# Four lanes of summing gathers instead of two, counts dealt over half pairs, dense stages moved

## The diff under test

Blocks 2 and 3 are summed by their transfers too, one after the other, in a lane of four slots beside the batches: four gathers after every third batch. The lanes of blocks 0 and 1 have four slots instead of six, so three slot groups are free from the start, and the batches begin with block 4: 288 adds instead of 336. Of them 44, 44 and 64 are placed in passes 1 to 3 (before: 48, 48, 72), the rest, 136 instead of 168, in the logits stage, one a step. Each pair of a pass is split in halves, with quads counted ahead of each half. The dense stages of groups 1, 2 and 3 and the loads of their rows are moved up. Left out below are the constants' uses in other waits and the scales of the first logits.

```diff
--- before.py
+++ after.py
@@ -24,7 +24,8 @@
 SLOT = 2
 GROUPS = 7
 LANES = 2
-LANE = 6
+LANE = 4
+SUMMED = 4
 NORM = 14
 NORM_CHUNKS = 7
 ROWS = 4
@@ -38,12 +39,14 @@
 
-PIECES_PASS = {0: (7, 8, 9, 10, 11, 12, 13, 14, 15, 16, 17, 18), 1: (28, 29, 30, 31, 37, 38, 39, 40, 41, 42, 43, 44)}
-PIECES_LOGITS = {2: (76, 78, 80, 82, 84, 85, 86, 87, 89, 91, 93, 95),
-                 3: (112, 114, 116, 118, 177, 178, 179, 180, 182, 184, 186, 188)}
-
-MIX_PASS, SUM_PASS, LOW_PASS = {0: 20, 1: 46}, {0: 23}, {0: 24}
-MIX_LOGITS, SUM_LOGITS, LOW_LOGITS = {2: 97, 3: 190}, {1: 0, 2: 101, 3: 193}, {1: 1, 2: 103, 3: 195}
+PIECES_PASS = {0: (7, 8, 9, 10, 11, 12, 13, 14, 15, 16, 17, 18), 1: (27, 28, 29, 30, 31, 32, 33, 34, 35, 36, 37, 38)}
+PIECES_LOGITS = {2: (58, 60, 62, 64, 66, 67, 68, 69, 71, 73, 75, 77),
+                 3: (102, 104, 106, 108, 150, 151, 152, 153, 155, 157, 159, 161)}
+
+MIX_PASS, SUM_PASS, LOW_PASS = {0: 20, 1: 40}, {0: 23, 1: 43}, {0: 24, 1: 44}
+MIX_LOGITS, SUM_LOGITS, LOW_LOGITS = {2: 79, 3: 163}, {2: 84, 3: 166}, {2: 86, 3: 168}
+
+ADDS_PASS = (0, 44, 88, 152)
 
 
 class Plan:
@@ -68,8 +71,9 @@
 
         self.place_batches()
 
-    def quads_by(self, i):
-        return max(0, min(self.quads, (i - 2) * self.quads // 45))
+    def quads_by(self, i, half=1):
+
+        return max(0, min(self.quads, (2 * i + half - 5) * self.quads // 90))
 
     def units_by(self, i):
         return min(self.units, self.quads_by(i + 1) // 2 + 1)
@@ -79,13 +83,15 @@
 
-        self.batches = [(b, r) for b in range(LANES, self.blocks) for r in range(self.rounds)]
+
+        self.batches = [(b, r) for b in range(SUMMED, self.blocks) for r in range(self.rounds)]
         self.adds = [(b, r) for b, r in self.batches if r > 0]
         self.last_add = {b: k for k, (b, r) in enumerate(self.adds) if r == self.rounds - 1}
-        self.logits_add = 7 * (self.rounds - 1)
         self.group_of, self.freed_by, self.landed, self.mid_until = {}, {}, {}, 0
-        free = deque([(GROUPS - 1, None), (GROUPS, ("low",))])
-        free += [(group, ("ret", group // 3)) for group in range(GROUPS - 1)]
+        lane = LANE // SLOT
+        free = deque((group, None) for group in range(LANES * lane, GROUPS))
+        free.append((GROUPS, ("low",)))
+        free += [(group, ("lane", 1)) for group in range(lane, LANES * lane)]
         late = deque()
         uses = [0] * (GROUPS + 4)
         done = 0
@@ -93,11 +99,13 @@
             while not free:
                 b, r = self.adds[done]
                 group = self.group_of[b, r]
-                if group == GROUPS and done >= self.logits_add:
+                if group == GROUPS and done >= ADDS_PASS[3]:
                     self.mid_until = done + 1
                 else:
                     free.append((group, ("add", done)))
-                if done == self.logits_add:
+                if done == ADDS_PASS[2] + 4:
+                    free += [(group, ("lane", SUMMED - 1)) for group in range(lane)]
+                if done == ADDS_PASS[3]:
                     free += [(GROUPS + 1 + a, ("cvt",)) for a in range(3)]
                 if late and done >= late[0][0]:
                     free.append(late.popleft()[1])
...
@@ -278,18 +288,24 @@
             return sum(1 for q in range(NP, p + 1) if q % RING == p % RING)
 
         def wait_ret_stored(eng, block):
-            eng.wait_ge(ret_stored[block % 2], 16 * (block // 2 + 1))
+            if block < SUMMED:
+                eng.wait_ge(lane_stored[block], 16)
+            else:
+                eng.wait_ge(ret_stored[block % 2], 16 * ((block - SUMMED) // 2 + 1))
+
+        def lane_landed(block, a):
+
+            turns = 1 if block < LANES else block - LANES + 2
+            return 16 * turns * len(range(a, K, LANE))
 
         def adds_by_pass(g, i):
 
             if g <= 0:
                 return 0
-            if g < 3:
-                return (g - 1) * 48 + min(48, (i + 1) * 48 // 46)
-            return 96 + (min(48, (i + 1) * 48 // 32) if i < 32 else 48 + min(24, (i - 31) * 24 // 16))
+            return ADDS_PASS[g - 1] + min(ADDS_PASS[g] - ADDS_PASS[g - 1], (i + 1) * (ADDS_PASS[g] - ADDS_PASS[g - 1]) // 47)
 
         def adds_by_block(n):
-            return min(len(pl.adds), 168 + max(0, n - 3))
+            return min(len(pl.adds), ADDS_PASS[NG - 1] + max(0, n - 3))
 
         parts = emb_parts.rearrange("p (c t h) -> p c t h", t=2, h=H)
         table = emb.rearrange("p (c h) -> p c h", h=H)
...
@@ -434,9 +450,25 @@
                         .then_inc(gather_in[group], 16)
 
             def store_ret(block):
-                total = gathered[:, block * LANE] if block < LANES else slots[pl.group_of[block, 0]][:, 0]
-                pool.wait_ge(ret_made, block + 1)
-                pool.dma_start(ret_dram[:, block], total).then_inc(ret_stored[block % 2], 16)
+                pool.wait_ge(ret_made, block - SUMMED + 1)
+                pool.dma_start(ret_dram[:, block], slots[pl.group_of[block, 0]][:, 0]).then_inc(ret_stored[block % 2], 16)
+
+            def store_lane(block):
+                pool.wait_ge(lane_made, block + 1)
+                pool.dma_start(ret_dram[:, block], gathered[:, block % LANES * LANE if block < LANES else 0])\
+                    .then_inc(lane_stored[block], 16)
+
+            def gather_lane(block, turn):
+
+                lane = block if block < LANES else 0
+                for n in range(turn * LANE, min(turn * LANE + LANE, K)):
+                    a = n % LANE
+                    to, landed = gathered[:, lane * LANE + a], sum_in[lane][a]
+                    if turn == 0:
+                        pool.indirect_dma_start(to, None, source, column(block, n)).then_inc(landed, 16)
+                    else:
+                        pool.wait_ge(landed, lane_landed(block, a) - 16 * len(range(a, K, LANE)) + 16 * turn)
+                        pool.indirect_dma_start(to, None, source, column(block, n), compute_op=ALU.add).then_inc(landed, 16)
 
             pool.iota(columns_i, [[1, P]], base=0, channel_multiplier=0)
             pool.iota(last_row_i, [[0, 1]], base=0, channel_multiplier=1)
@@ -449,20 +481,17 @@
             pool.drain().then_inc(consts_made, 1)
 
             pool.wait_ge(ret_rows_made, 1)
-            for first in range(0, K, LANE):
-                if first > 0:
-                    pool.wait_ge(hots_made, 13 * first // LANE)
+            turns = -(-K // LANE)
+            for turn in range(turns):
+                if turn > 0:
+                    pool.wait_ge(hots_made, 9 * turn)
                 for block in range(LANES):
-                    for n in range(first, min(first + LANE, K)):
-                        to, landed = gathered[:, block * LANE + n % LANE], sum_in[block][n % LANE]
-                        if first == 0:
-                            pool.indirect_dma_start(to, None, source, column(block, n)).then_inc(landed, 16)
-                        else:
-                            pool.wait_ge(landed, 16 * (n // LANE))
-                            pool.indirect_dma_start(to, None, source, column(block, n), compute_op=ALU.add)\
-                                .then_inc(landed, 16)
+                    gather_lane(block, turn)
+            pool.wait_ge(ret_rows_made, 2)
+
             def load_ret(g):
 
+                assert stored >= 4 * g + 4
                 for block in range(4 * g, 4 * g + 4):
                     wait_ret_stored(pool, block)
                 if g == 0:
@@ -471,21 +500,33 @@
                     pool.wait_ge(dense_made, 12 * (g - 1) + 8)
                 pool.dma_start(ret_raw, ret_dram[:, 4 * g:4 * g + 4]).then_inc(raw_in, 16)
 
-
-
-            load_after = {(6, 8): 0, (8, 14): 1, (12, 14): 2}
-            pool.wait_ge(ret_rows_made, 2)
-            stored = 0
-            for block, r in pl.batches:
-                if (block, r) in load_after:
-                    load_ret(load_after[block, r])
+            stored = SUMMED
+            for index, (block, r) in enumerate(pl.batches):
+                if index == 4:
+                    store_lane(0)
+                    store_lane(1)
+                for turn in range(turns):
+                    if index == 6 + 3 * turn:
+                        if turn == 0:
+                            wait_ret_stored(pool, 0)
+                        gather_lane(2, turn)
+                    if index == 58 + 3 * turn:
+                        if turn == 0:
+                            wait_ret_stored(pool, 2)
+                        gather_lane(3, turn)
+                if index == 56:
+                    store_lane(2)
+                if index == 100:
+                    store_lane(3)
+                if index == 102:
+                    load_ret(0)
+                if index == 126:
+                    load_ret(1)
+                if index == 214:
+                    load_ret(2)
                 event = pl.freed_by[block, r]
-                if event is not None and event[0] == "ret":
```

(65 more changed lines are left out.)

## The computation

```python
mask = (sequence_ids != 0)[..., None]                  # 2048 x 200 ids; out of range is clamped
gathered = item_embeddings[jnp.clip(sequence_ids - 1, 0)]   # table 12500 x 512, float32
seq_emb = jnp.where(mask, gathered, 0.0)
denom = jnp.maximum(mask.sum(axis=1), 1)
pooled = seq_emb.sum(axis=1) / denom
user_rep = pooled @ W_rec.T + b_rec
retrieved = item_embeddings[retrieved_indices].mean(axis=1) # 2048 x 50 rows
concat = jnp.concatenate([user_rep, retrieved], axis=1)
gate = jax.nn.sigmoid(concat @ gate_W.T + gate_b)
fused = gate * user_rep + (1.0 - gate) * retrieved
logits = fused @ proj_W.T + proj_b                     # 2048 x 12500
```

## The kernel as it stood

| | |
|---|---|
| time, median of 3 runs | 2374.57 us (2369.43 to 2377.15) |
| profiled execution, time and span | 2378.23 us, 2376.5 us |
| TensorE matmul busy | 2162.3 us (91%) |
| VectorE busy | 1547.4 us (65%) |
| GpSimd busy | 1127.6 us (47%) |
| ScalarE busy | 705.7 us (30%) |
| chain that ended last, by engine | PE 47%, POOL 19%, DVE 18%, issue 6% |

### Its profile

The page is one execution under the profiler, slowest core; times in us unless marked ns, Lnnn a source line. Parts: engine busy times, 40 slices in busy tenths (PEclk is TensorE's granted clock), DMA queues, the critical chain, the costliest instruction groups (busy, mean ns, idle before and its releaser), DMA issues.

```text
span 2376.5 us, 31268 instructions
## 1 busy us (share of the span) xinstructions
PE 2162.3 (91%) x12548; PEld 1097.1 (46%) x12548; DVE 1547.4 (65%) x1750; ACT 705.7 (30%) x947; POOL 1127.6 (47%) x830
## 2 busy tenths in 40 slices
PE   5669999899899999998998886899879999999999
PEld 4545555455555554443443343344334444444444
DVE  8998889788878884443677664678662544434443
ACT  6856665344444442232211111121111100000000
POOL 5754620766556657677288876588830000000000
PEclk9769999999999999999999998999989999999999
DMA  8989985777676779798488887598962555455553
GB/s 307 334 176 284 295 268 207 255 240 238 213 228 221 235 224 369 231 342 270 164 292 276 295 306 245 175 311 291 303 224 78 168 165 162 160 166 169 169 161 120
DMA packets 199055, 554.77 MB, mean 233 GB/s; under 512 B 20992, under 2 KB 104192, under 8 KB 195584
## 3 DMA queue, kind: packets, MB, share of 16 engines
q1 hardware_dynamic: 127424, 334.62, 40.7%
q0 software_dynamic: 71488, 218.16, 31.0%
HBM read 416.21 MB, written 136.48 MB: 233 GB/s over the span
## 4 chain that ended last, share of the span: by engine, by line
PE 47%; POOL 19%; DVE 18%; issue 6%; DVEq 4%; DMA 3%; ACT 2%; another core or an unknown queue 0%; SPq 0%; POOLq 0%; ACTq 0%
PE pooled_ps L983 20%; POOL gathered L433 14%; PE pooled_ps L910 13%; DVE row_hots L527 5%; PE count_ps L983 5%; POOL counts L433 5%; PE count_ps L938 5%; DVE keys L529 4%; DVEq L570 3%; PE count_ps L893 3%; DVE gathered L571 3%; ACT counts L747 2%; DMA mid<-emb 1%; DVE ring L534 1%; DMA row_hots<-ret_dram 1%
## 5 line engine op out<-in xcount | busy, mean ns | idle before, releaser
L433 POOL DMA_INDIRECT gathered<-emb,ret_rows x556 | 736.1, 1324 | 350.6 <-issue 157.8
L910 PE MATMUL pooled_ps<-mid,ring 128*128 128x512 f16 x3136 | 717.1, 384 | 16.1 <-DVE ring L534 7.0
L910 PEld LDWEIGHTS pooled_ps<-mid,ring 128*128 128x128 f16 x3136 | 303.2, 99 | 369.1 <-issue 44.6
L983 PE MATMUL pooled_ps<-counts,keys 128*128 128x500 f16 x1920 | 439.3, 386 | 34.0 <-DVE ring L714 13.4
L714 DVE SCALAR_TENSOR_TENSOR ring<-pooled_ps,out_scale,counts 128x500 f32<-128x500 f32 x320 | 235.2, 736 | 336.3 <-PE pooled_ps L983 331.2
L983 PE MATMUL pooled_ps<-counts,mid 128*128 128x500 f16 x1920 | 411.8, 374 | 0.0
L527 DVE TENSOR_TENSOR row_hots<-pair_columns,keys 128x2048 f16<-128x2048 f16 x256 | 312.9, 1222 | 81.3 <-PE count_ps L893 59.5
L893 PE MATMUL count_ps<-keys,row_hots 128*128 128x98 f16 x4096 | 270.6, 227 | 88.7 <-DVE keys L529 71.7
L983 PEld LDWEIGHTS pooled_ps<-counts,keys 128*128 128x128 f16 x1920 | 190.3, 101 | 270.9 <-issue 47.6
L571 DVE TENSOR_TENSOR gathered<-gathered 128x1024 f32<-128x1024 f32 x186 | 228.0, 1226 | 126.2 <-DMA gathered<-emb,ret_rows 91.2
L893 PEld LDWEIGHTS count_ps<-keys,row_hots 128*128 128x128 f16 x4096 | 241.7, 108 | 142.0 <-DVE keys L529 90.1
(11 more groups left out here) (101 smaller groups left out, 1078.5 us busy)
## 6 DMA issues: line engine op xcount, KB each, us to landing
logits<-ring SPq DMA_DIRECT2D x100, 1000.0 KB
ring<-emb_parts SPq DMA_DIRECT2D x147, 512.0 KB
counts<-proj_t SPq DMA_DIRECT2D x50, 1000.0 KB
counts<-emb SPq DMA_DIRECT2D x14, 1792.0 KB, 12.1
mid<-emb SPq DMA_DIRECT2D x49, 512.0 KB
emb_parts<-ring SPq DMA_DIRECT2D x49, 512.0 KB
counts<-proj_b SPq DMA_DIRECT2D x50, 250.0 KB
gathered<-emb,ret_rows POOLq DMA_INDIRECT x656
```

The lines of the kernel that those rows point to most:

```text
L433: pool.indirect_dma_start(slots[group][:, a], None, source, column(block, r * SLOT + a))\
L910: last = pe.matmul(pooled_ps[:, m], ring_v[:, p % RING, c, part, m * P:(m + 1) * P], cvt[:, p % CVT, c], start=(i == 0 and c == 0 and part ...
L983: last = pe.matmul(logit_ps[n % BANKS][:, 0:W], fused[half][:, f, k, j * P:(j + 1) * P], strip_parts[:, t % 2, w, k, :], start=(k == 0 and ...
```

## A guess before measuring

GpSimd's row gathers were taken to bound the first half of the logits stage, TensorE passes 0 to 3 and the rest of that stage. 2374.6 - 47 - 8 - 5 + 17 = 2332, about 2330 us, range 2280 to 2366.

## Timing with the edit

Run time went down by 1.5%.

The changed kernel took 2339.31 us (median of 4 runs, 2332.79 to 2342.11) beside 2372.82 us for the kernel before on the same chip: a ratio of 0.9851, 95% interval 0.9835 to 0.9867, 33.5 us faster. The profiled execution took 2341.4 us and spans 2339.7 us. 2330 us was forecast, with 43 us of gain. In the changed kernel there are still two lanes, of four slots each: blocks 2 and 3 use the slots of block 0's lane after it, so four is the number of summed blocks, not of lanes.

What follows compares the result with a forecast made beforehand.

Steps and rivals of the forecast that it cites:

- The chain of the gathers in the logits stage: First half of logits stage: 66 fewer gathers save 115 us, 27 more steps behind cost 68 us, net about 47 us.
- The 27 steps: Logits stage: last users' dense stage moves from step 177 to 150, so 27 steps of 2.53 us follow, 68 us more.
- The earlier load in pass 3: Pass 3: loading the second user group's rows, 7.6 us on the chain, comes earlier and should save about 8 us.
- The half pairs: Passes: counts dealt over half pairs may save 5 us.
- GpSimd's load in passes 1 and 2: Passes 1 and 2: GpSimd needs 248 to 281 us in 240 us each; 15 to 20 us charged for both.
- loss from the pair: The two mis-sized terms together: 5 us saved by half pairs against 17 us charged for GpSimd's load.
- The way to slower that was named: Passes 1 and 2: summing gathers at 2.10 us or above, GpSimd 55 us behind in each, counts stall; near 2420 us, slower 0.09.

## Afterwards

### Why the prediction was right, and which terms were not

**The main cause.** The kernel became 33.5 us faster because the logits stage lost 58 us (1220.3 to 1162.3 us), which the passes before it did not give back in full: pass 0 ended 12.6 us earlier and pass 3 was 10.4 us shorter, but passes 1 and 2 were 44.2 us longer, since GpSimd was full there. In the logits stage each add of two rows stands between two evictions of VectorE, and GpSimd's two gathers for it, at 1.76 us each (337 gathers in 594.8 us), take longer than a step of 2.53 us. With 32 adds moved from pass 3 back into this stage (168 again instead of 136), and the dense stages of the last two groups at their old steps, it took 1218.3 us, beside 1157.9 us of the same kernel without those adds: the number of adds left for the stage accounts for all of its gain. About half of it shows as TensorE's waits for retrieved rows in front of the dense stages: 29.9 us before, none after, 34.3 us with the 32 adds back. Whether a still later dense stage would have saved part of that with 168 adds was not tried. That the passes before gave back no more is owed to the counts dealt over half pairs, which alone made the kernel before 25 us faster.

**The chain of the gathers in the logits stage: right, both terms somewhat small.** The prediction took 66 gathers of 1.74 us out of it, 115 us, and put 27 steps of 2.53 us back, 68 us, since the last dense stage moved up by 27 steps: 47 us net. Measured from the start of the stage to the landing of the last rows, the chain became 131.7 us shorter (594.6 to 462.9 us) with 66 gathers fewer (337 to 271), and the stretch behind it 73.7 us longer: 58 us net. The 27 steps were a way to count, not the cause: with the dense stages of the last two groups put back 18 and 27 steps, the kernel took 2337.3 us beside 2339.3 us. The waits for the retrieved rows before those stages were where the delay showed, not where it arose.

**The earlier load in pass 3: borne out.** 8 us were forecast; pass 3 became 10.4 us shorter, and the wait of 10.4 us that TensorE had there for the second group's rows is gone. The load was not tested alone, and pass 3 also holds 8 adds less.

**The half pairs: mis-sized.** The prediction gave them 5 us. Alone on the kernel before they made it 25 us faster (2372.3 to 2347.3 us): TensorE's waits for one-hots in passes 1 and 2 fell from 31.5 to 9.6 us, and these passes became 26 us shorter. No row stood behind the 5 us; the row of these 31.5 us of waits would have given a bound near the right size, since 21.9 us of it are most of what the half pairs took away there (TensorE's matmuls of the two passes only fell from 446 to 440 us).

**GpSimd's load in passes 1 and 2: seen, and mis-sized.** The prediction put GpSimd's need at 248 to 281 us a pass, with 94 plain and 50 summing gathers, and set it against passes of 240 us, with 15 to 20 us to pay for both. The counts were nearly right (98 plain and 46 summing in pass 1, 90 and 46 in pass 2), and the need came out near the lower end: bars of 209.9 us and gaps of 42 us are 252 us in pass 1, and 198.4 us with 40 us of gaps are 239 us in pass 2. A plain gather of the batches took 1.24 us there instead of the 1.44 us of the forecast, a summing one 1.86 us. Pass 1 also holds a wait of 20 us for the first two blocks' sums, which the kernel before had too (23.3 us) and the prediction left out, and pass 2 holds 17.6 us of waits for a slot. The step that failed is the price: 15 to 20 us for both passes, where they became 44 us longer. And the passes that GpSimd holds up would have been shorter by then. Without the 46 later gathers of blocks 2 and 3 the passes took 231 and 220 us instead of 270 and 256 us: these gathers cost 75 us. Of these 24 us go when the same gathers copy instead of summing (2311.3 us for the whole), and 51 us more when they are left out as well (2260.5 us). Taken in this order, the number of gathers is two thirds of the cost, their kind one third. The wait moved along a chain: GpSimd's 101 us of waits for a free slot shrank to 17.6, VectorE's waits for rows grew from 7.6 to 86.5, TensorE's for one-hots from 31.5 to 59.1 us. The busy share of the DMA engines rose too, from 0.72 and 0.70 to 0.88 and 0.87; the two runs with copies and without these gathers lowered it together with GpSimd's time, so how far the DMA engines share in the cost is not shown.

**Why the sum came out.** That 2339 us lies so near 2330 us is in part luck: the two mis-sized terms have opposite signs. The prediction had 12 us of loss from the pair, and the runs show 44 us in passes 1 and 2 (21.6 and 22.6) against 12.6 us of gain in pass 0; the logits stage then gave 11 us more than forecast and pass 3 2 us. With only one of the two terms put right, 25 us for the half pairs or 75 us for GpSimd's load, the prediction's own sum would have come to 2312 or 2390 us. The way to slower that was named, GpSimd late in passes 1 and 2 and the counts stalled with it, is the mechanism that ran, though a summing gather took 1.86 us and not its 2.10; it cost 75 us where 110 us would have been needed for its 2420 us.

**What follows for the parts.** The half pairs alone, on the kernel before, are worth 25 us; the two more blocks in the lane, with all that was moved for them, add 8 us to that (2347.3 to 2339.3 us), not far beyond the spread of the runs. In the other order the moved blocks come first: the changed kernel without the half pairs took 2352.4 us, 21 us less than the kernel before, and the half pairs add 13 us, since GpSimd then holds passes 1 and 2 whatever the counts do. The two more blocks move work out of a stage that GpSimd limits into two passes that TensorE had limited until GpSimd was full there too.

### What to carry to other kernels

When work is moved from one stage to another on an engine that is not the bottleneck, add up its bars, its gaps and its forced waits over the new stage, and compare the sum with the length that the stage will have after the change, not with the one before. The time that an engine spends waiting for free buffers is what it has to give: here 101 us in two passes, of which 17.6 us were left. Where a wait ends in front of a late stage, test whether moving that stage changes anything before crediting it: here, with 136 adds in front of it, moving it changed nothing, and 32 more adds cost 60 us.

### What the runs showed of the hardware

A gather that sums into its destination held GpSimd 1.86 us in passes 1 and 2, the same gather as a copy 1.43 us, for 128 rows of 2 KB each; the mean busy share of the DMA engines in these passes was 0.88 and 0.87 with the sums and 0.76 with the copies, though the bytes are nearly the same (243 GB/s over 526 us, 254 GB/s over 503 us). The Trainium skill, in "DMA: Bandwidth & Descriptors", section "SWDGE vs HWDGE vs iDMA", says that a DMA that accumulates can only be issued from GpSimd, whose cores compute its descriptors in software; the trace agrees so far as GpSimd is held for each of them.

The time for which one gather holds GpSimd is not a fixed price. The plain gathers of the batches took 1.24 us each in passes 1 and 2 beside summing gathers, 1.33 us beside copies, 1.45 us in the kernel before, and 1.50 us where the 46 later gathers of blocks 2 and 3 were left out. Whether GpSimd or the DMA engines behind it set the length of these bars is not shown: the runs that took load off the one took it off the other too.

The bar of a gather is not its transfer: the last one of the changed kernel has a bar of 1.59 us at 1629.16 us, and its rows land at 1640.26 us. The Trainium skill, in "Perfetto Trace Analysis", section "DMA Instruction — SWDGE (GPSIMD)", says that the profiler ends such an instruction when its descriptors are written, not when the data has moved; this row agrees.
